# Reordering the loads at the start of each batch's attention, and the masks of its last quad

### Which function is being tuned?

```python
def block(x):                                    # x: (4, 1024, 256) float32
    xn = layernorm(x)
    q, k, v = heads(xn @ w_qkv.T + b_qkv)        # 16 heads of 16
    attn = softmax(causal(q @ k.T / sqrt(16)))
    s = merge(attn @ v) @ w_out.T + b_out
    scores = xn @ w_gate_router.T                # (4, 1024, 8)
    top, idx = top_k(scores, 2)
    weights = spread(softmax(top), idx)
    hidden = silu(gate_e(xn)) * up_e(xn)         # 8 experts, 96 wide
    g = silu(sum_e(weights_e * down_e(hidden)))
    return x + s * g
```

### What was edited?

- For batches 1 to 3 the first four row loads go to the queue ahead of the shift rows; in batch 0 they follow them. The wait for the scatter moves with them.
- The loads of stack 1, which stood in one run at the start of the batch, are spread over chunks 1 to 7, and the store of the previous batch's results goes to chunk 8.
- The masks of the last quad (steps 54 to 71) leave GpSimd's affine select for a minimum with a constant matrix on VectorE.
- Batch 0's expert tiles start two chunks later, and with them its gathers, its combining and its tanhs.
- The next batch's tokens are transposed one chunk earlier; what is left of combining and silu comes after the next batch's routing; the read of the heads moves from chunks 0 and 1 to chunks 1 and 2; `slot` and `prob` get two buffers.

```diff
-TOKENS_CHUNK = BCHUNKS - 5
+TOKENS_CHUNK = BCHUNKS - 6
+MASKS_OFF = 3 * STEPS
+
+def ffn_start(b):
+    return 2 if b == 0 else 0
+
+def gather_at(b):
+    return 2 * (FFN_CHUNKS + ffn_start(b) + 1)
...
                 for b in range(B):
                     sp.wait_ge(qk_low, NQK * (b + 1))
                     load_stack(b, 0)
-                    sp.wait_ge(norms_ready, 3 * (b + 1))
-                    load_stack(b, 1, (0,))
+                    if b:
+                        sp.wait_ge(scattered, TOPK * NT * 16 * (b + 1))
+                        for i in range(XS_BUFS):
+                            load_rows(b, i)
                     sp.wait_ge(mid_split, b + 1)
                     load_shift(0)
-                    load_stack(b, 1, (1,))
-                    load_shift(1)
-                    if b:
-                        store_results(b - 1)
                     sp.wait_ge(gap_top_done, b + 1)
...
-                    sp.wait_ge(scattered, TOPK * NT * 16 * (b + 1))
-                    for i in range(XS_BUFS):
-                        load_rows(b, i)
+                    if b == 0:
+                        sp.wait_ge(scattered, TOPK * NT * 16)
+                        for i in range(XS_BUFS):
+                            load_rows(b, i)
                     if b + 1 < B:
                         sp.dma_start(tokens[:], x_v[b + 1]).then_inc(x_loaded, 16)
+                    sp.wait_ge(norms_ready, 3 * (b + 1))
                     for c in range(1, BCHUNKS):
...
+                        if quad == 0:
+                            if chunk <= SIDES * PAIRS:
+                                side, n = divmod(chunk - 1, PAIRS)
+                                load_stack(b, 1, (side,), (n,))
+                            if chunk == SIDES * PAIRS + 1:
+                                load_shift(1)
+                            if chunk == SIDES * PAIRS + 2 and b:
+                                store_results(b - 1)
...
                 def masks(b, n):
                     columns = DIAGONALS[n // 2 % NCHUNK]
-                    if not columns:
+                    if not columns or n >= MASKS_OFF:
                         return
...
+                def late_masks(b, n):
+                    columns = DIAGONALS[n // 2 % NCHUNK]
+                    if not columns or n < MASKS_OFF:
+                        return
+                    dve.wait_ge(exp_done, BSTEPS * b + n + 1)
+                    for col in columns:
+                        block = prob_slot(n)[:, :, col:col + P]
+                        last = nc.vector.tensor_tensor(block, block, keep[:].unsqueeze(1).to_broadcast([P, SIDES, P]), ALU.min)
+                    last.then_inc(late_mask_done, 1)
...
+                        late_masks(b, 2 * c - 2)
+                        late_masks(b, 2 * c - 1)
...
-                    for t in range(combines, NT):
-                        combine(b, t)
-                    for t in range(silus, NT):
-                        silu(b, t)
                     if b + 1 < B:
                         for t in range(NT):
                             best_experts(b + 1, t)
...
                         where_placed(b + 1)
+                    for t in range(combines, NT):
+                        combine(b, t)
+                    for t in range(silus, NT):
+                        silu(b, t)
```

More of the change, by code:

```diff
@@ L34 @@
 NEG = -3.0e38
+BIG = 3.0e38
 NTILES = TOPK * S // P + E - 1
@@ L90, with combine_chunk, tanh_chunk, tanhs @@
 FFN_CHUNKS = NTILES + 3
-GATHER_AT = 2 * (FFN_CHUNKS + 1)
 SECONDS = 4
-COMBINE_CHUNK = GATHER_AT // 2 + 3
-TANH_AT = 2 * COMBINE_CHUNK + 2
-TANHS = (BSTEPS - TANH_AT + 1) // 2
-TOKENS_CHUNK = BCHUNKS - 5
+TOKENS_CHUNK = BCHUNKS - 6
 NORM_CHUNK = 4
-def masks_before(g):
-    quad, chunk = divmod(g, NCHUNK)
-    return 2 * (quad * MASKED + sum(map(bool, DIAGONALS[:chunk])))
+MASKS_OFF = 3 * STEPS
[3 more added lines that the diff above has]
+    return 2 * (FFN_CHUNKS + ffn_start(b) + 1)
+def combine_chunk(b):
+    return gather_at(b) // 2 + 3
+def tanh_chunk(b):
+    return combine_chunk(b) + 1
+def tanhs(b):
+    return max(0, BCHUNKS - tanh_chunk(b))
+def masks_before(g, late):
+    b, c = divmod(g, BCHUNKS)
+    quad, chunk = divmod(c, NCHUNK)
+    here = sum(map(bool, DIAGONALS[:chunk]))
+    quads = 1 if late else NQ - 1
+    inside = here if late and quad == NQ - 1 else 0 if late else min(quad, quads) * MASKED + (here if quad < quads else 0)
+    return 2 * (b * quads * MASKED + inside)
 def loads_of(i, quads):
@@ L132, in build @@
         every = sb("every", [P, P], BF16)
+        keep = sb("keep", [P, P], BF16)
         expert = sb("expert", [P, E])
@@ L176, in build @@
         top_atf = sb("top_atf", [P, NT, TOPK])
-        gap, gap_exp, prob = sb("gap", [P, NT]), sb("gap_exp", [P, NT]), sb("prob", [P, TOPK, NT])
+        gap, gap_exp, prob = sb("gap", [P, NT]), sb("gap_exp", [P, NT]), sb("prob", [P, 2, TOPK, NT])
         pick = sb("pick", [P, TOPK, NT, E])
@@ L180, in build @@
         tiles_a, tiles_b = sb("tiles_a", [P, 2 * E]), sb("tiles_b", [P, 2 * E])
-        slot_f, slot = sb("slot_f", [P, TOPK, NT]), sb("slot", [P, TOPK, NT], I32)
+        slot_f, slot = sb("slot_f", [P, TOPK, NT]), sb("slot", [P, 2, TOPK, NT], I32)
         owner_f, owner = sb("owner_f", [1, NTILES]), sb("owner", [1, NTILES], I32)
@@ L249, in build @@
                                                          "shift_high", "shift_split", "shift_loaded"))
-        score_ready, exp_done, mask_done, pv_done, heads_done = (sem(n) for n in ("score_ready", "exp_done", "mask_done", "pv_done", "heads_done"))
+        score_ready, exp_done, mask_done, late_mask_done, pv_done, heads_done = (
+            sem(n) for n in ("score_ready", "exp_done", "mask_done", "late_mask_done", "pv_done", "heads_done"))
         tok_ready, sum_inv, attn_ready, attn_tready, attn_high, attn_split = (sem(n) for n in ("tok_ready", "sum_inv", "attn_ready", "attn_tready", "attn_high", "attn_split"))
@@ L394, in _ @@
                                 load_max_shift(b, quad)
[L395 to L399, removed]
+                        i = c - ffn_start(b) + XS_BUFS - 1
+                        if XS_BUFS <= i < NTILES:
+                            load_rows(b, i)
+                        i = c - ffn_start(b) - 4
+                        if 0 <= i < NTILES:
+                            store_rows(b, i)
+                        if quad == 0:
[6 more added lines that the diff above has]
+                                store_results(b - 1)
+                        elif quad + 1 < NQ:
                             if chunk == 0:
@@ L430, in _ @@
                 pool.wait_ge(const_made, 5)
-                nc.gpsimd.tensor_copy(before[:], flat)
+                nc.gpsimd.tensor_copy(before[:], flat).then_inc(const_made, 1)
+                pool.wait_ge(const_made, 6)
+                nc.gpsimd.memset(flat, BIG).then_inc(const_made, 1)
+                pool.wait_ge(const_made, 7)
+                nc.gpsimd.affine_select(out=flat, in_=flat, compare_op=ALU.is_ge, fill=0.0, base=0,
+                                        pattern=[[1, P]], channel_multiplier=-1).then_inc(const_made, 1)
+                pool.wait_ge(const_made, 8)
+                nc.gpsimd.tensor_copy(keep[:], flat)
                 for e in range(E):
@@ L439, in _ @@
                 nc.gpsimd.iota(tile_no[:], pattern=[[1, NTILES]], base=0, channel_multiplier=0).then_inc(const_made, 1)
-                pool.wait_ge(const_made, 6)
+                pool.wait_ge(const_made, 9)
                 nc.gpsimd.tensor_copy(tile_nof[:], tile_no[:]).then_inc(pool_consts, 1)
                 nc.gpsimd.memset(values[:, :, :, HD:VW], 1.0).then_inc(const_made, 1)
-                pool.wait_ge(const_made, 7)
+                pool.wait_ge(const_made, 10)
                 for side in range(SIDES):
@@ L470, in scatter @@
                         for k in range(TOPK):
-                            nc.gpsimd.indirect_dma_start(out=xs_rows[:, :], out_offset=bass.IndirectOffsetOnAxis(ap=slot[:, k, t:t + 1], axis=0),
+                            nc.gpsimd.indirect_dma_start(out=xs_rows[:, :], out_offset=bass.IndirectOffsetOnAxis(ap=slot[:, b % 2, k, t:t + 1], axis=0),
                                                          in_=tokens[:, t, :], in_offset=None).then_inc(scattered, 16)
@@ L478, in gather @@
                     nc.gpsimd.indirect_dma_start(out=to, out_offset=None, in_=y_rows[:, :],
-                                                 in_offset=bass.IndirectOffsetOnAxis(ap=slot[:, k, t:t + 1], axis=0)).then_inc(gathered[t % SECONDS], 16)
+                                                 in_offset=bass.IndirectOffsetOnAxis(ap=slot[:, b % 2, k, t:t + 1], axis=0)).then_inc(gathered[t % SECONDS], 16)
                 def masks(b, n):
                     columns = DIAGONALS[n // 2 % NCHUNK]
-                    if not columns:
+                    if not columns or n >= MASKS_OFF:
                         return
@@ L502, in _ @@
```

(85 more changed lines are left out.)

### What does the profiler show before the change?

One profiled execution on the slowest core, in us unless ns is written; L12 is line 12 of the kernel. 1 busy time (PEld: TensorE's weight loads), 2 busy tenths in 40 slices (PEclk: granted clock), 3 DMA queues, 4 the chain that ended last, 5 costly groups with the idle time before them and its releaser, 6 DMA issues.

```text
span 776.2 us, 14270 instructions
## 1 busy us (share of the span) xinstructions
PE 608.4 (78%) x4526; PEld 377.4 (49%) x4526; DVE 380.9 (49%) x1186; ACT 441.8 (57%) x776; POOL 257.5 (33%) x422
## 2 busy tenths in 40 slices
PE   1840999997883699998897199999888279999776
PEld 1730555553573355553486155554367245555235
DVE  6760356533674146552587035553377314444247
ACT  2440677778451477778553177777835047777741
POOL 5560121128274021216637011113827302121650
PEclk9975799999998599999799579999999759999969
DMA  9269336432249527442229924642326932744232
GB/s 304 101 144 151 95 93 128 106 85 80 84 116 155 170 69 136 99 112 64 88 70 170 180 83 101 128 104 67 94 69 143 139 104 69 144 104 100 64 101 70
DMA packets 61325, 87.02 MB, mean 112 GB/s; under 512 B 10290, under 2 KB 50356, under 8 KB 61108
## 3 DMA queue, kind: packets, MB, share of 16 engines
q1 hardware_dynamic: 55092, 69.12, 39.4%
q0 software_dynamic: 6144, 16.79, 8.2%
HBM read 32.26 MB, written 27.66 MB: 77 GB/s over the span
## 4 chain that ended last, share of the span: by engine, by line
PE 64%; DVE 9%; SPq 8%; POOL 7%; issue 6%; ACT 3%; DMA 2%; POOLq 0%; ACTq 0%
PE ps L718 16%; PE ps L703 11%; PE ps L271 11%; PE ps L272 7%; PE ps L273 7%; PE ps L609 5%; PE ps L632 3%; POOL ffn L478 2%; SPq L355 2%; POOL second L478 2%; POOL probs L490 2%; SPq L344 2%; SPq L343 2%; DMA xs<-xs_rows 1%; ACT probs L899 1%
## 5 line engine op out<-in xcount | busy, mean ns | idle before, releaser
L899 ACT ACTIVATE probs<-ps 128x1024 f32<-128x1024 f32 x288 | 288.6, 1023 | 45.3 <-PE ps L703 45.2
L490 POOL TENSOR_SCALAR_AFFINE_SELECT probs<-probs 128x256 f32<-128x256 f32 (+1 forms) x224 | 97.1, 449 | 388.7 <-ACT probs L899 387.9
L718 PE MATMUL ps<-probs,values 128*32 128x512 f32 (+3 forms) x1536 | 164.4, 525 | 27.1 <-POOL probs L490 27.1
L703 PE MATMUL ps<-q_stack,k_stack 50*128 50x512 f32 (+3 forms) x768 | 121.1, 408 | 2.7 <-ACT probs L899 2.6
L1127 DVE TENSOR_TENSOR xst_lo<-ps,xst_hi 128x256 fp32r<-128x256 f32 x92 | 39.1, 424 | 158.0 <-ACT xst_hi L852 157.0
L852 ACT ACTIVATE xst_hi<-ps 128x256 fp32r<-128x256 f32 x92 | 35.5, 385 | 124.5 <-PE ps L609 124.5
L609 PE MATMUL ps<-ident,xs 128*128 128x128 f32 x184 | 44.2, 325 | 74.3 <-DMA xs<-xs_rows 74.2
L609 PEld LDWEIGHTS ps<-ident,xs 128*128 128x128 f32 x184 | 19.9, 151 | 140.7 <-DMA xs<-xs_rows 75.3
L471 POOL DMA_INDIRECT xs_rows<-tokens,slot x64 | 63.8, 997 | 68.5 <-DVE slot L1051 50.2
L703 PEld LDWEIGHTS ps<-q_stack,k_stack 50*128 50x128 f32 x768 | 61.3, 196 | 49.6 <-ACT probs L899 30.8
L718 PEld LDWEIGHTS ps<-probs,values 128*32 128x32 f32 x1536 | 36.5, 112 | 64.3 <-issue 29.7
(11 more groups left out here) (164 smaller groups left out, 1109.0 us busy)
## 6 DMA issues: line engine op xcount, KB each, us to landing
q_stack<-qk_parts SPq DMA_DIRECT2D x96, 128.0 KB, 4.0
k_stack<-qk_parts SPq DMA_DIRECT2D x96, 128.0 KB, 4.0
xs<-xs_rows SPq DMA_DIRECT2D x92, 128.0 KB, 2.4
y_rows<-y SPq DMA_DIRECT2D x92, 128.0 KB, 1.7
tokens<-in_x SPq DMA_DIRECT2D x4, 1024.0 KB, 5.6
res<-in_x SPq DMA_DIRECT2D x4, 1024.0 KB, 5.3
out<-ffn SPq DMA_DIRECT2D x16, 256.0 KB, 3.0
xs_rows<-second SPq DMA_DIRECT2D x1, 2944.0 KB, 18.2
```

What stands on the lines that cost most here:

```text
L490: last = nc.gpsimd.affine_select(out=diagonal, in_=diagonal, compare_op=ALU.is_ge, fill=0.0, base=0, pattern=[[0, diagonal.shape[1]], [1, ...
L703: last = nc.tensor.matmul(ps[:, 2 * (n % 2) + side, col:col + q1 - q0], ks[at, p, j * P:(j + 1) * P], qs[at, p, q0:q1], start=True, stop=True)
L718: last = nc.tensor.matmul(ps[VW * h:VW * (h + 1), 4 + q0 // CH, q0 % CH:q0 % CH + q1 - q0], values[:, j, quad * QUAD + h, :], prob_slot(2 ...
L899: nc.scalar.activation(prob_slot(n), ps[:, 2 * (n % 2):2 * (n % 2) + 2, :], ACT.Exp).then_inc(exp_done, 1)
```

### What were the times without the change?

| | us |
|---|---|
| median of 3 runs | 783.27 |
| the profiled execution | 778.06 |
| its span | 776.2 |
| TensorE busy (matmul) | 608.4 (78%) |
| ScalarE busy | 441.8 (57%) |
| VectorE busy | 380.9 (49%) |
| GpSimd busy | 257.5 (33%) |
| mean granted TensorE clock | 0.891 |

### Faster or slower?

Change in run time: -6.2%.

The changed kernel takes 734.0 us (median of 4 runs, 729.88 to 739.11) against 783.21 us before: a ratio of 0.9375 with a 95% interval of 0.9314 to 0.9436, 49.2 us less. The profiled execution took 729.88 us.

What follows compares the result with a forecast made beforehand. The prediction took the sync engine's queue and GpSimd, not TensorE, as the bound where the change acts. Its sum was 783 - 32 - 12 - 13 = 726 us, raised to 729 for new waits, range 712 to 749.

Steps and rivals of the forecast that it cites:

- the main cause: At a batch's attention start, the sync engine's queue issues second-stack loads and stores before the row loads; TensorE waits 74.2 us.
- Three starts, 32 us: Batches 1 to 3: row loads ahead of shifts let TensorE start near 248 instead of 259.3, 10.5 us each.
- The first batch, 12 us: Batch 0 keeps row loads behind the scatter but starts with two attention chunks alone, saving about 12 of 22.6 us.
- The masks, 13 us: Last quad: masks moved from GpSimd to VectorE save 13 us of TensorE's 27.1 us wait; part of it stays.
- The second stack's loads inside the chunks, at no charge: Second stack's loads move into chunks paced by TensorE and ScalarE, as later stacks' loads already do; nothing charged.
- New waits, 3 us: No place named: new waits meet some of the gain, raising the sum from 726 to 729 us.

### Why was the prediction right or wrong?

The forecast was 729 us, in a range of 712 to 749, from 783; the measured time is 734.0 us, and the gain of 49 us has the main cause that was named. But one step failed, and two of the others have their cause or size off; that the total came out within 5 us is in part luck, as the gains were 7 us larger than forecast and the new waits 12 us longer.

**The main cause.** The gain comes from the sync engine's queue: between the shift vectors and the first matmul of a batch stood the loads of a stack that is not read for another nine chunks. The kernel before with only the queue's order changed took 737.5 us (ratio 0.9411), 48.5 us less than the kernel before measured with it, against 49 for the whole change; what the rest of the change wins and loses nearly cancels. In the traces of the two kernels the four starts take 76.3 and 28.5 us.

**Three starts, 32 us: right.** The prediction held that of 15.9 us between shift vectors and first matmul only four shift loads of 0.6 us and one landing would remain, 10.5 us less in each of batches 1 to 3. It is 4.9 us now; with the first exponential as the mark, 11.1, 11.1 and 11.8 us less, 34.0 in all. What the sum did not separate: putting the rows ahead of the shifts alone brought 21.9 us, spreading the second stack alone 44.2 us, the first batch included, and both 48.5. The two are largely substitutes, and the spreading is the stronger: it also takes the second stack's loads out of flight, and the last shift row lands after 1.9 us instead of 6.2. The row loads left 5.6 us after the scatter's last issue had ended, not 3, still 5.7 us ahead of the shift loads; that lead came with the moved combining (below), which delays the shift vectors. With the combining moved back, the issues of batch 1's row loads end just as the shift vectors are ready.

**The first batch, 12 us: the size right by luck, the cause wrong.** The start did get 13.9 us shorter. The prediction put this down to two chunks of attention ahead of the experts. Without them the kernel took 731.7 us, no slower, and with the queue's order alone the first start was already 12.6 us shorter: the second stack's loads had stood ahead of its row loads as well. The order of the queue shows it; the prediction took up only that the row loads stay behind the scatter.

**The masks, 13 us: the mechanism right, a little small.** TensorE's wait of 27.1 us for masks on GpSimd fell to 4.7 us for masks on VectorE and 8.2 us for exponentials on ScalarE, 14.2 us less; that a part would stay was forecast. With the masks put back the kernel took 751.0 us, so they are worth 15 us by the ratios, 17 by the medians. A mask took 0.418 us where 0.35 was taken from a neighbour of the same size, and VectorE had the room.

**The second stack's loads inside the chunks, at no charge: right.** With the queue's order alone the chunks of the four batches took 469.3 us against 467.3 before, 2 us.

**New waits, 3 us: the step that failed.** They cost 14 to 15 us. What is left of combining, with its silu, was moved behind the next batch's routing. There VectorE is needed by everybody: it does 5.9 us of combining while TensorE waits for the low parts of queries and keys and for the attention to be read, so that the stretch from the slots (each token's place in its expert's list) to the next shift vectors grew from 28.4 us to 33.0, 31.8 and 31.3. With the old order and all else of the change the kernel took 718.5 us (ratio 0.9193 against 0.9375). The prediction gave this move no term, though in the kernel before VectorE was busy 22.9 of the 27.0 us from 385 to 412 us, around the slots at 398.8 us. So the sum should have read 34 + 14 + 16 - 15 = 49: three gains of 64 us and one loss that the diff brought along. The first two terms are from the traces and the other two from runs with intervals of some 4 us to each side, so that it meets the measured 49 this closely says little.

Not settled: how the 14 to 15 us of the order divide. The traces, 11.1 us apart, show 6.7 us of longer path and 2.3 us in the tail after the last batch. The granted clock was 0.928 to 0.933 in the four runs with the old order and 0.903 to 0.923 in those of the changed kernel; but it was 0.909 to 0.916 with the queue's order alone, which has the old order too, so what raised it is open.

### What carries over to other kernels?

A queue that issues loads in program order is a path like any engine's: put ahead of a wait only what is read right behind it, and spread what is read later over the work in between; what is left in flight slows the small load that everybody waits for. Work moved off the end of a stage lands somewhere: look at what the same engine does there and who waits for it, before calling it free. When a change has several parts, undo each alone: here one part of it cost 14 to 15 us and was hidden by the others.

### What did the runs show of the hardware?

- Of four loads of one partition each (the shift rows) the last landed 1.9 us after its issue with little else in flight, 6.2 us with the second stack's loads of 128 KB in flight, and 4.8 us in the first batch, right behind the first stack's loads. A piece of the scatter landed after 2.4 us alone and after 7.5 us with the first stack's loads in flight.
- The mean granted clock of TensorE differs between runs of the same kernel: the four runs of the changed kernel took 729.88, 733.12, 734.87 and 739.11 us at mean granted clocks of 0.923, 0.913, 0.909 and 0.903. The spread of 1.3% is larger than the effect of the two chunks of attention ahead.
- Shorter holes did not keep the clock up. At the start of batch 1 TensorE had no matmul for 5.9 us, up to 234.9; the clock was at its lower level (0.50 of full, 1.2 GHz) from 233.8 to 247.4 us, 12.5 us of matmuls, and at batch 2, after a hole of 5.8 us, from 404.4 to 421.4, 16.0 us of them. These are the windows, two of the changed kernel, then one of the kernel before (after 17 us without matmuls, batch 1), each from:to, us, busy us of PE, PEld, DVE, ACT and POOL, granted clock, DMA share, GB/s:

```profile
233.80:247.40 13.60, 12.47 (x53) 7.80 (x53) 3.06 (x10) 8.05 (x14) 0.82 (x2) 0.50 0.96 170
404.40:421.40 17.00, 15.99 (x68) 9.21 (x68) 4.03 (x13) 10.15 (x17) 2.36 (x6) 0.50 0.74 149
...
259.30:269.80 10.50, 10.49 (x42) 5.99 (x43) 2.39 (x8) 7.41 (x12) 0.81 (x2) 0.50 0.54 163
```

The longer stretch at batch 2 is why its fourth chunk took 4.9 us there and 3.5 in the batches beside it; with the masks back on GpSimd the lower level lasted 17 us and the fourth chunk 4.9 in batches 1 and 3, and 13.6 and 3.5 in batch 2. In the kernel before the lower level went on for 10.5 us after the first matmul, no longer than here.
